# Graph layers on one core: batch statistics merged into the second node pass, and a softmax recurrence written in another order

## The edit

The statistics and the node pass become one block: each engine goes on to its node work behind its part of the statistics, and TensorE's first product with `w2s` waits for `f_w`. The loads of the first two chunks of `hs` are issued in the node pass, with halves 16 and 17. In the last loop the maximum scan takes its scores from PSUM as its first operand and does max, then add; its first column has an operation of its own (`first`). One difference (score minus running maximum, `gap`) is left; ScalarE splits it by two Relus into the part below (for the weight) and the part above (for the decay) and takes both exponentials, the decay into one PSUM bank `pD`, from which both sums read it. The separate subtraction for `dd` and its minimum with `nb` are gone.

```diff
         with nc.Block() as block:
             @block.sync
                 for c in range(4):
                     load_means(sp, c)
+                def load_first(m, k):
+                    if m in (16, 17):
+                        load_features(sp, m - 16)
-                pipelined(sp, HALVES, [(0, load), (2, load_next_means), (5, keep)])
-                for c in range(2):
-                    load_features(sp, c)
+                pipelined(sp, HALVES, [(0, load), (2, load_next_means), (2, load_first), (5, keep)])
             @block.vector
-                chained(nc.vector.tensor_tensor(w2s[:, :], w2a[:, :], bank[2][:, 0:128], ALU.mult))
+                nc.vector.tensor_tensor(w2s[:, :], w2a[:, :], bank[2][:, 0:128], ALU.mult).then_inc(f_w, 1)
...
                 def project(n, k):
                     after(pe, g_ht, n)
+                    if n == 0:
+                        pe.wait_ge(f_w, 1)
...
-            pK, pC, pV = (bank[i] for i in (0, 3, 4))
+            pK, pC, pV, pD = (bank[i] for i in (0, 3, 4, 7))
...
                 def starts(c, k):
                     after(act, i_mark, c)
-                    after(act, i_cap, c, 2)
+                    after(act, i_max, c, 2)
...
+                def cut(c, k):
+                    after(act, i_gap, c)
+                    nc.scalar.activation(below[c % 2], gap[c % 2], ACT.Relu, scale=-1.0)
+                    nc.scalar.activation(above[c % 2], gap[c % 2], ACT.Relu).then_inc(i_cut, 1)
                 def exp(c, k):
-                    after(act, i_cap, c)
-                    nc.scalar.activation(ee[k], ee[k], ACT.Exp)
-                    nc.scalar.activation(dd[k], dd[k], ACT.Exp).then_inc(i_exp, 1)
+                    after(act, i_cut, c)
+                    after(act, i_sum, c, 4)
+                    nc.scalar.activation(ee[k], below[c % 2], ACT.Exp, scale=-1.0).then_inc(i_exp, 1)
+                    after(act, i_sum, c, 1)
+                    nc.scalar.activation(pD[:, 0:CE], above[c % 2], ACT.Exp, scale=-1.0).then_inc(i_decay, 1)
...
-                pipelined(act, ECH, [(3, exp), (4, inverses), (7, put), (1, starts)])
+                pipelined(act, ECH, [(3, cut), (3, exp), (4, inverses), (1, starts), (7, put)])
...
                 def scores(c, k):
                     after(pe, i_kq, c)
-                    after(pe, i_diff, c, 2)
+                    after(pe, i_gap, c, 2)
+                    after(pe, i_edge, c, 1)
...
-                    if k == 0 and c > 0:
-                        nc.vector.tensor_copy(mx[0][:, 0:1], mx[3][:, CE:CE + 1])
-                    nc.vector.tensor_tensor_scan(mx[k][:, 1:CE + 1], nb[c % 2], pS[c % 2][:, 0:CE],
-                                                 mx[(k - 1) % 4][:, CE:CE + 1] if c else mx[0][:, 0:1], ALU.add, ALU.max).then_inc(i_max, 1)
-                def differences(c, k):
-                    nc.vector.tensor_tensor(dd[k], mx[k][:, 0:CE], mx[k][:, 1:CE + 1], ALU.subtract)
-                    nc.vector.tensor_tensor(ee[k], pS[c % 2][:, 0:CE], mx[k][:, 1:CE + 1], ALU.subtract).then_inc(i_diff, 1)
-                def cap(c, k):
-                    nc.vector.tensor_tensor(dd[k], dd[k], nb[c % 2], ALU.min).then_inc(i_cap, 1)
+                def first(c, k):
+                    if c == 0:
+                        nc.vector.tensor_copy(mx[s][:, 0:1], nb[s][:, 0:1]).then_inc(i_edge, 1)
+                    else:
+                        nc.vector.scalar_tensor_tensor(mx[s][:, 0:1], pS[1 - s][:, CE - 1:CE], mx[1 - s][:, CE - 1:CE],
+                                                       nb[s][:, 0:1], ALU.max, ALU.add).then_inc(i_edge, 1)
+                def maximum(c, k):
+                    nc.vector.tensor_tensor_scan(mx[s][:, 1:CE], pS[s][:, 0:CE - 1], nb[s][:, 1:CE], mx[s][:, 0:1],
+                                                 ALU.max, ALU.add).then_inc(i_max, 1)
+                def gaps(c, k):
+                    nc.vector.tensor_tensor(gap[s], pS[s][:, 0:CE], mx[s], ALU.subtract).then_inc(i_gap, 1)
...
+                    after(dve, i_decay, c)
-                    nc.vector.tensor_tensor_scan(ll[s], dd[k], ee[k], ll[1 - s][:, CE - 1:CE], ALU.mult, ALU.add)
+                    nc.vector.tensor_tensor_scan(ll[s], pD[:, 0:CE], ee[k], ll[1 - s][:, CE - 1:CE], ALU.mult, ALU.add)
                     after(dve, i_w, c)
-                    nc.vector.tensor_tensor_scan(oo[k], dd[k], wv[s], oo[(k - 1) % 4][:, CE - 1:CE],
+                    nc.vector.tensor_tensor_scan(oo[k], pD[:, 0:CE], wv[s], oo[(k - 1) % 4][:, CE - 1:CE],
                                                  ALU.mult, ALU.add).then_inc(i_sum, 1)
-                pipelined(dve, ECH, [(1, times), (2, maximum), (5, attend), (2, differences), (3, weigh), (2, cap),
+                pipelined(dve, ECH, [(2, first), (1, times), (2, maximum), (5, attend), (2, gaps), (3, weigh),
                                      (3, accumulate)])
```

More of the change, by code:

```diff
@@ L925, in _ @@
                 pipelined(pe, ECH, [(0, marks), (2, transpose), (3, project), (4, products)])
-        f_v, f_p, f_a, f_b = sem("f_v"), sem("f_p"), sem("f_a"), sem("f_b")
+        f_v, f_p, f_a, f_b, f_w = sem("f_v"), sem("f_p"), sem("f_a"), sem("f_b"), sem("f_w")
         scratch = [buf[i // 4][:, i % 4 * 128:i % 4 * 128 + 128] for i in range(14)]
@@ L950, in load_half, with all_stored, load_features, gather_means @@
             sp.dma_start(half(k), nodes(x, m, k)).then_inc(g_load[k], 16)
+        g_store = [nc.alloc_semaphore(name=f"g_store{k}") for k in range(SLOTS)]
+        HX, HF = 6, 4
+        h_hs, h_ag = ([nc.alloc_semaphore(name=f"h_{n}{k}") for k in range(HF)] for n in ("hs", "ag"))
+        hs = [b[:, 0:CE] for b in buf[12:14] + spare[16:18]]
+        def all_stored(eng, slots):
+            for k in slots:
+                eng.wait_ge(g_store[k], 16 * ((HALVES + SLOTS - 1 - k) // SLOTS))
+        def load_features(eng, c):
+            eng.dma_start(hs[c % HF], whole(hs_d, c)).then_inc(h_hs[c % HF], 16)
+        def gather_means(pool, c):
+            for t in range(TE):
+                col = c * TE + t
+                nc.gpsimd.indirect_dma_start(mean_rows[c % HF][:, t, :], None, mean_d[:, :],
+                                             bass.IndirectOffsetOnAxis(ap=srci[:, col:col + 1], axis=0)
+                                             ).then_inc(h_ag[c % HF], 16)
+        g_norm, g_relu, g_tr, g_ht, g_y, g_exp, g_cut, g_elu, g_back, g_sum = (
+            sem("g_" + n) for n in ("norm", "relu", "tr", "ht", "y", "exp", "cut", "elu", "back", "sum"))
+        GROUPS = NCH * GR
+        def own(n):
+            return 2 if n % 2 else 1
+        def tile_of(n, t):
+            return node_rows[n // 2 % SLOTS // 2][:, 4 * (n % GR) + t, :]
+        def after(eng, sema, n, back=0):
+            if n - back >= 0:
+                eng.wait_ge(sema, n - back + 1)
         with nc.Block() as block:
+            hT, xe, wv = ([buf[q + b] for b in range(4)] for q in (0, 4, 8))
+            pT, pY, pO = bank[0:2], bank[2:5], bank[5:8]
             @block.sync
@@ L958, in _, with load, keep, load_next_means @@
                     load_means(sp, c)
+                def load(m, k):
+                    if m >= SLOTS:
+                        sp.wait_ge(g_store[m % SLOTS], 16 * (m // SLOTS))
+                        load_half(sp, m, m % SLOTS)
+                def keep(m, k):
+                    sp.wait_ge(g_sum, 2 * m + 2)
+                    first = DUP if m >= HALVES - 2 else 0
+                    sp.dma_start(nodes(out, m, m % SLOTS, first), half(m % SLOTS, first)).then_inc(g_store[m % SLOTS], 16)
+                def load_next_means(m, k):
+                    c = m // 2 + 4
+                    if m % 2 == 0 and c < ECH:
+                        sp.wait_ge(m_scat[c % 4], 16 * TE * (c // 4))
+                        load_means(sp, c)
+                def load_first(m, k):
+                    if m in (16, 17):
+                        load_features(sp, m - 16)
+                pipelined(sp, HALVES, [(0, load), (2, load_next_means), (2, load_first), (5, keep)])
             @block.vector
@@ L1017, in program @@
-        g_store = [nc.alloc_semaphore(name=f"g_store{k}") for k in range(SLOTS)]
-        HX, HF = 6, 4
-        h_hs, h_ag = ([nc.alloc_semaphore(name=f"h_{n}{k}") for k in range(HF)] for n in ("hs", "ag"))
-        hs = [b[:, 0:CE] for b in buf[12:14] + spare[16:18]]
-        def all_stored(eng, slots):
-            for k in slots:
-                eng.wait_ge(g_store[k], 16 * ((HALVES + SLOTS - 1 - k) // SLOTS))
-        def load_features(eng, c):
-            eng.dma_start(hs[c % HF], whole(hs_d, c)).then_inc(h_hs[c % HF], 16)
@@ L1030, in gather_means @@
-        def gather_means(pool, c):
-            for t in range(TE):
-                col = c * TE + t
-                nc.gpsimd.indirect_dma_start(mean_rows[c % HF][:, t, :], None, mean_d[:, :],
-                                             bass.IndirectOffsetOnAxis(ap=srci[:, col:col + 1], axis=0)
```

(68 more changed lines are left out.)

## What the kernel has to compute

```python
h = jnp.maximum(_layernorm(x), 0.0)
# layer 0, node update: agg is the mean of edge features by target
z = jnp.concatenate([h, agg], axis=1)
x = x + elu(batchnorm_train(z @ W2 + b2, g2, be2))
# layer 1, attention
h = jnp.maximum(_layernorm(x), 0.0)
scores = jnp.einsum('ehd,ehd->eh', q[c], k[r]) / math.sqrt(HD)
smax = segment_max(scores, c)
ex = jnp.exp(scores - smax[c])
alpha = ex / (segment_sum(ex, c)[c] + EPS)
out = segment_sum(alpha[:, :, None] * v[r], c)
x = x + out.reshape(n, D) @ Wo.T + bo
```

## Where the time went without the edit

| what | value |
|---|---|
| time, median of 3 runs | 2009.91 us (2007.32 to 2011.87) |
| the profiled execution's own time | 2018.34 us |
| its span | 2016.6 us |
| VectorE busy | 1774.9 us (88%) |
| TensorE busy | 1532.9 us (76%) |
| ScalarE busy | 1486.7 us (74%) |
| GpSimd busy | 1336.8 us (66%) |
| mean granted TensorE clock | 0.935 of full speed |
| scatter of the last loop, L1189 | 200 transfers, 313.7 us busy |

### One profiled run, no edit

The page is one execution under the profiler, slowest core; times in us unless marked ns, Lnnn a source line. Parts: engine busy times, 40 slices in busy tenths (PEclk is TensorE's granted clock), DMA queues, the critical chain, the costliest instruction groups (busy, mean ns, idle before and its releaser), DMA issues. The chain is left out here.

```text
span 2016.6 us, 30375 instructions
## 1 busy us (share of the span) xinstructions
PE 1532.9 (76%) x7418; PEld 961.8 (48%) x7418; DVE 1774.9 (88%) x5331; ACT 1486.7 (74%) x3215; POOL 1336.8 (66%) x1010
## 2 busy tenths in 40 slices
PE   2888888832699996899999994777777677776762
PEld 1777777700465664555555552444444233333331
DVE  5999999789787873999999994999999599999990
ACT  2999999876455554999999993999999445554440
POOL 3766666468788852865555566888884048888887
PEclk9999999955799998999999997999999899999985
DMA  5999999589799974899999986788887334433421
GB/s 159 293 290 288 288 290 286 178 297 353 249 305 286 312 222 143 267 311 306 305 310 309 306 278 166 211 229 231 227 231 197 102 88 105 104 99 89 109 72 36
DMA packets 294162, 450.07 MB, mean 223 GB/s; under 512 B 83614, under 2 KB 197380, under 8 KB 287716
## 3 DMA queue, kind: packets, MB, share of 16 engines
q1 hardware_dynamic: 157490, 296.30, 48.2%
q10 hardware_dynamic: 56498, 89.70, 13.6%
q0 software_dynamic: 80000, 62.14, 12.9%
HBM read 244.71 MB, written 205.20 MB: 223 GB/s over the span
## 5 line engine op out<-in xcount | busy, mean ns | idle before, releaser
L1189 POOL DMA_INDIRECT out_rows<-gram,scai x200 | 313.7, 1569 | 160.8 <-ACT gram L1457 100.8
L434 POOL DMA_INDIRECT mean_d<-gram,scai x200 | 245.8, 1229 | 204.6 <-issue 103.2
L407 POOL DMA_INDIRECT bufs<-in_x,srci x200 | 242.2, 1211 | 138.8 <-issue 80.0
L1033 POOL DMA_INDIRECT gram<-mean_d,srci x200 | 272.6, 1363 | 75.5 <-issue 65.2
L1154 PE MATMUL bank<-bufs,w2s 128*128 128x512 f32 x392 | 216.2, 633 | 31.7 <-DVE bufs L1098 31.2
L614 PE MATMUL bank<-hn 128*128 128x129 f32 x1568 | 192.1, 281 | 55.8 <-ACT hn L579 53.1
L614 PEld LDWEIGHTS bank<-hn 128*128 128x128 f32 x1568 | 182.7, 195 | 67.2 <-ACT hn L579 64.3
L676 POOL DMA_INDIRECT xa<-in_x,dsti x104 | 135.6, 1304 | 59.9 <-issue 31.1
L676 POOL DMA_INDIRECT hn<-in_x,dsti x96 | 125.2, 1304 | 34.3 <-issue 33.1
L1161 PEld LDWEIGHTS bank<-ident,bufs 128*128 128x128 f32 x784 | 97.7, 141 | 104.5 <-issue 101.8
L1098 DVE SCALAR_TENSOR_TENSOR bufs<-bank,bn,bufs 128x512 f32<-128x512 f32 x196 | 143.9, 734 | 0.1
(11 more groups left out here) (259 smaller groups left out, 4395.8 us busy)
## 6 DMA issues: line engine op xcount, KB each, us to landing
mean_d<-xp ACTq DMA_DIRECT2D x25, 2000.0 KB
xa<-in_x SPq DMA_DIRECT2D x25, 1024.0 KB, 6.9
xa<-in_x SPq DMA_DIRECT2D x50, 512.0 KB, 6.4
xp<-in_x SPq DMA_DIRECT2D x24, 1024.0 KB, 7.1
xp<-in_x SPq DMA_DIRECT2D x48, 512.0 KB, 6.2
out_rows<-xa SPq DMA_DIRECT2D x48, 512.0 KB
out_rows<-xp SPq DMA_DIRECT2D x48, 512.0 KB
hs_d<-bufs SPq DMA_DIRECT2D x50, 250.0 KB
```

The costliest lines, as they stand in the source:

```text
L407: nc.gpsimd.indirect_dma_start(dest[k][:, t, :], None, table[:, :], bass.IndirectOffsetOnAxis(ap=index[:, col:col + 1], axis=0)).then_inc( ...
L434: nc.gpsimd.indirect_dma_start(mean_d[:, :], bass.IndirectOffsetOnAxis(ap=scai[:, col:col + 1], axis=0), mean_rows[c % 4][:, t, :], None, ...
L1033: nc.gpsimd.indirect_dma_start(mean_rows[c % HF][:, t, :], None, mean_d[:, :], bass.IndirectOffsetOnAxis(ap=srci[:, col:col + 1], axis=0)) ...
L1189: nc.gpsimd.indirect_dma_start(out[:, :], bass.IndirectOffsetOnAxis(ap=scai[:, col:col + 1], axis=0), rows[k][:, t, :], None, bounds_check ...
```

## Timing with the edit

The kernel now needs 4.4% less time.

| | before | after |
|---|---|---|
| time, median | 2010.89 us (4 runs) | 1923.32 us (4 runs) |
| ratio, with 95% interval | | 0.9563 (0.9531 to 0.9596) |
| profiled execution: time, span | 2018.34, 2016.6 us | 1922.72, 1921.0 us |
| VectorE busy | 1774.9 us | 1712.8 us |
| ScalarE busy | 1486.7 us | 1538.5 us |

A forecast was written before the change was run, and what follows sets the result against it. VectorE was taken to bound the last edge loop, with GpSimd setting the end; 60 to 75 us there, about 7 for the node pass and 5 to 8 for features sum to about 80: 1928 us, range 1903 to 1962.

The forecast's parts named there:

- The forecast for the loop: Last edge loop: the shorter VectorE list and less GpSimd backlog, partly offset by GpSimd's pace, together save 60 to 75 us.
- The shorter list: Last edge loop, VectorE: a subtraction and the minimum leave, a one-column operation enters; 6.1 us a chunk, about 50 us less.
- The blocking of GpSimd: Last edge loop: scans with one PSUM operand stop holding up scatters; about 30 us of the 48 us backlog goes.
- the forecast loss to GpSimd's pace: Last edge loop: the gain is partly offset because GpSimd, at 4 x 1.49 = 6.0 us a chunk, sets the pace; unsized.
- the node pass: Ahead of the VectorE-bound node pass: the merged block removes 8.33 us of VectorE idle time, saving about 7 us.
- The early features: TensorE's 7.26 us wait for the first features shrinks and the store queue is freed of them: 5 to 8 us.
- The feared opposite: Last loop: ScalarE's decay through one PSUM bank is exposed, 1.4 us waiting a chunk, about 2030 us; slower given 0.04.

## Review

### Why the prediction was right on the whole, and where it was wrong

**The main cause.** The change took the time from 2010.89 to 1923.32 us (ratio 0.9563, 0.9531 to 0.9596; forecast 1928 us), and most of it comes from the last edge loop, in which VectorE's list became shorter and the two sums came to read the decay from PSUM. That loop is 77.8 us shorter in the traces, and with it alone changed the kernel took 1929.88 us (ratio 0.9622, 76 us). Crossing its two causes gives, from the loop's first VectorE product to the end of the span:

| VectorE's list | sums read the decay from SBUF | from PSUM |
|---|---|---|
| old | 421.1 us | 396.2 us |
| new | 368.3 us | 343.3 us |

The shorter list is worth 53 us in either column, the place of the decay 25 us in either row; the same loop differs by 2 or 3 us from kernel to kernel. The forecast for the loop was 60 to 75 us, and 77.8 were measured.

That the two columns agree is in part chance, since the 53 us come about in two ways. With the decay in PSUM GpSimd's transfers are free with either list (238.9 and 238.8 us busy), and the gain is VectorE's shorter chunk. With the decay in SBUF GpSimd hardly paused beyond its 0.30 us of issue in either kernel and set the end (the span ended 48.3 and 48.6 us behind VectorE); there the shorter list gained by holding transfers up less, 264.1 us busy in place of 313.7.

**The shorter list.** The forecast was 6.1 us a chunk in place of 7.10, about 50 us over 50 chunks, from a subtraction and a minimum that leave VectorE (0.59 us each) and a one-column operation that comes in, on a VectorE that never idles. The trace shows 6.04 us, and 53 us came of it. ScalarE took over the work for 51.8 us more of busy time without becoming the limit.

**The blocking of GpSimd.** The forecast was that transfers stretched to 3.77 us beside scans with both streams in SBUF return to 1.19 us once one stream comes from PSUM. They do: the mean of the 200 transfers is 1194 ns, where it was 1569. With the old list on VectorE and only the decay moved to PSUM the mean was 1195 ns too; with the new list and the decay put back into SBUF it rose to 1321 ns, with transfers of 2.74 us beside the scans. So it is the scans' operand that holds transfers up; the number of operations on VectorE changes only how many are held. The Trainium skill's page "SBUF — State Buffer", section "Who interferes with whom", says that a VectorE instruction with two SBUF inputs contends with a GpSimd instruction that reads SBUF. These traces agree: beside scans with both inputs in SBUF transfers took up to 3.77 and 2.76 us, beside scans with one in PSUM 1.19 us. The 25 us are what this cost here. The size was put at about 30 us of the 48 us by which GpSimd ended behind VectorE; it is 25, and only part of that is from the end: VectorE's part of the loop became 9.6 us shorter with the old list and 10.9 with the new one, and what follows it 15.3 and 14.1.

**What limits the loop now.** The prediction took something off this gain because the pace would now be GpSimd's. In the trace after, its 200 transfers run from 1613.8 to 1915.9 us: 302 us, and at the bare 1.49 us each they need 298. VectorE's 50 chunks at 6.04 us make 302 us too. So both engines are at their limit, the forecast loss to GpSimd's pace did not come, and the span still ends 34.5 us behind VectorE.

**The step that failed: the node pass.** The prediction said that the node pass is bound by VectorE, so that the 8.33 us of idle time that the merged block removes come back as about 7 us. The merged block does start VectorE's normalizing 8 us sooner after the statistics begin (6.4 us in place of 14.5), but statistics and node pass took 437.6 us in place of 437.7: nothing was gained. VectorE ran into the node loads of the second lap instead. (A half is 1,024 nodes, two of the 196 groups; there are eight buffers for halves, so the second lap starts with the 17th group.) It waited 11.7 us for them, where it had waited 1.4; the first row is from before, the second from after:

```profile
DVE hn L1084 <- DMA xa<-in_x: 1.4, 1, 1.4
...
DVE hn L1059 <- DMA xa<-in_x: 11.7, 3, 7.5
```

Counted from VectorE's first copy of the statistics, the addition of the 9th group came after 45.0 us before and after 34.5 us in the changed kernel, that of the 17th after 64.4 and 63.5 us. The head start of 10 us was gone when the second lap began.

These loads wait for the stores of the first lap, and the stores stand on SyncE's queue behind two loads of means, which wait for GpSimd's scatters. The merge did not bring those forward: the first store was issued 31.5 us after the statistics began before, and 31.4 us in the changed kernel. With the loads of the next means issued 6 halves behind the node loads in place of 2, and step by step 2 again, the first store came after 19.9 us, VectorE's waits were gone, the 17th group's addition came after 51.3 us, and the two stages took 425.6 us. So VectorE does pace most of the node pass (415 of 424 us busy in the kernel before), but the start had a limit of its own. That 80 us were forecast in all and 87.6 measured hides this miss: the loop gave more than the upper end of its forecast, and the two errors offset each other in part.

**The early features.** The forecast was 5 to 8 us. The first VectorE operation of the edge loop came 20.5 us after the last addition of the node pass, in place of 28.9; with the two feature loads put back behind the last store it was 28.5 us, and TensorE waited 7.49 us for them again. So they gave 8 us. The rest of the edge loop took 4.4 us less in the trace after. That is not put down to the change: the same loop, from its first to its last operation of one kind, took 322.7 us in the kernel before and 312.5 us in the kernel with the last loop alone changed, and the two share every line up to its end.

**The feared opposite** was ScalarE's exponential into the one PSUM bank between two accumulations. It runs in 0.59 us while VectorE works on the next chunk, and of the 7.1 us that VectorE waited in the whole loop none was for it. The forecast's time for this case, about 2030 us, fits 0.4 us more a chunk than before (6.1 and 1.4 in place of 7.10) and counts nothing for what the other steps would still have gained.

### What to carry to other kernels

Where GpSimd issues indirect transfers beside a busy VectorE, look at the length of single transfers and at what VectorE runs at that moment: a stream moved to PSUM can free GpSimd without VectorE doing less. Before counting a head start at the front of a stage as gained, follow the queue that feeds the second lap of its buffers; an in-order queue that waits for another engine hands the old schedule back. A loop with two engines close to the limit wants both priced: with the decay in SBUF GpSimd set the end here, and a shorter list on VectorE still gained 53 us, as GpSimd's transfers were held up less.

### What the runs showed of the hardware that was not expected

It is not the scans alone that hold up a transfer, and not every transfer beside one is held. On the timeline after, near the end of the last loop, an ordinary product of two SBUF tensors does it:

```profile
1884.27 1.73 POOL L1181 DMA_INDIRECT out_rows<-gram,scai  x1 [0.30 <-issue]
1884.30 0.65 DVE L1548 TENSOR_TENSOR bufs<-xa,bufs 128x500 f32<-128x500 f32 x1
```

The product is over at 1884.95 us, the transfer at 1886.00, 1.05 us later. In the kernel with the decay put back into SBUF the transfer of 2.74 us was over 1.00 us after the second scan. A free transfer takes 1.19 us, so a held one seems to get little further than its first 0.2 us before VectorE's operation is over, and operations back to back can hold it all through (3.77 us before). The same product left alone a transfer that had begun 0.47 us before it in the steady state (1804.09 us, 1.19 us long). That the moment lies about 0.2 us after the start fits these rows; no run tested it by itself.

A scan with one stream from PSUM costs VectorE about as much as one with both from SBUF: with the old list the first of the two sums took 1248 ns with the decay in PSUM and 1251 ns in SBUF, with the new list 1263 and 1255 ns: the two agree within 1%.
